# GNN layers on one core: SyncE fetches two tiles of 104 by single rows, ScalarE takes over the slabs' loads

## The chip, the cores and the metric

One core of one Trainium2 chip. The number is device time of one execution in microseconds (us), as the median of several runs. Engines: TensorE (PE, its weight loads PEld), VectorE (DVE), ScalarE (ACT), GpSimd (POOL), SyncE (SP). SP computes nothing here; it issues transfers and reads registers.

## What is computed

Two graph layers over 12,500 nodes of 96 features and 412,500 edges sorted by destination. Layer L0 is two GINE convolutions, layer L1 one message layer with batch statistics; each layer ends in a residual sum and a layer norm. Cut to what matters here:

```
def gine_conv(x, src, dst, e, W1, b1, W2, b2):        # twice
    msg = relu(x[src] + e)                             # a row of x for each edge
    h = x + segment_sum(msg, dst)
    h = relu(h @ W1 + b1)
    return relu(h @ W2 + b2)

# L1: the linear layer on [x[row], x[col], edge_feat] is split by its three parts
message = batchnorm(relu([x[row], x[col], edge_feat] @ W_msg + b_msg))
agg = segment_sum(message, col)
```

Every pass over the edges needs `table[src]`, one row of 96 floats (384 bytes) for each edge, from a table in HBM: the input rows, then `h1_rows`, then `p_rows`.

## The kernel before

There are three passes over all edges, `edge_pass("conv0")`, `("conv1")` and `("last")`, and a short `finish`. Edges are padded to S = 124 slabs of T = 26 tiles of P = 128 edges. A loop runs ITERS = 31 iterations `k`, each over V = 4 slabs `j` (104 tiles). A slab is worked on in NC_ = 7 chunks of 4 tiles (the last of 2); a chunk goes through a software pipeline that `staged` writes out for PE, ACT and DVE with lags of 0 to 4 chunks: hidden layer of the edge attributes (`ps_hid`, `conv_hid`), its product (`ps_pre`, line L1382), the sum with the gathered rows (`add_gathered`, L708), relu and a split into three bf16 parts (L649, L656, L662, L667), the sum by destination (`ps_win`, L673). In conv1 the edge statistics run beside it (`feat`, `srow`), and in conv0 and conv1 the node layers of finished nodes run beside the later iterations (`node_stages`); in `last`, from iteration START = 6 on, SP loads two tiles of node features an iteration (`load_features`, `nf_in`).

The gathered rows come in two ways. **POOL** issues one indirect DMA a tile (`gather`, L285): 128 rows by an index column of `idx[j]`. **SP** fetches what `HAND` names, here one tile of the 104 (slab 3, tile 15): it reads byte places in groups of 16 into registers (L593) and issues one 384-byte transfer a row (L597) in `fetch_rows`. The places lie in `hand_at` in HBM, made in the prologue from the source nodes (`hand_n`), and come back by iterations in `hand_i`.

Order on the engines around the change: SP's `body(k)` does for each slab `next_idx` (an index tile, after a wait for the additions of the slab that used the buffer), `slab_rows` (the attribute rows `row[r]`, two buffers, after a wait for the hidden layer of the slab two back; in conv1 also `srow`, in `last` also the row of `near` and, after a wait on `pre`, seven 32x96 blocks of `q_rows` into `w_q`), then its part of the hand tile. POOL's `gpsimd_windows` waits for the index tile, for the buffer `got[j]` to be used, and with `near=True` twice a chunk for PE (`close`: four to five chunks of `seg`, one to two of `pre`), so that it runs no further ahead. In conv0 the gathers of slabs 0 and 1 are issued in the prologue. The prologue of conv0 on SP, in order: index tiles, `dst_t`, `dst_n` (124 rows), the edge weights, the hidden weights, the hand nodes (31 rows of 128 single elements), the store of `near_b`, 19 constants.

Of the kernel before, what the change touches and what calls it, by code (L numbers as in the profile page):

```python
# [26 lines left out]
P = 128  # L27
# [8 lines left out]
LEAD = 2  # L36
# [25 lines left out]
HAND = [(V - 1, 15, ((1, 0, 48), (2, 48, 96), (3, 96, P)))]  # L62
HAND_OF = {"conv0": 1, "conv1": 1, "last": 1}
# [61 lines left out]
def staged(eng, iters, width, plan, ahead=None, start=None, side=()):  # L125
# [24 lines left out]
    phases(eng, iters, iters if start is None else start, body)  # L150
# [15 lines left out]
def gnn_kernel(nc, a, out):  # L166
# [22 lines left out]
    with ctx:  # L189
# [121 lines left out]
        class Preparation:  # L311


            def __init__(self, where):
                self.dst_i = sb("dst_i", [P, S * T], I32, where)
# [10 lines left out]
                self.near_b = sb("near_b", [S, T * P], BF16, where)  # L326
                self.hand_n = [sb(f"hand_n{h}", [ITERS, P], I32, where) for h in range(len(HAND))]

# [7 lines left out]
            def loads(self, sp, s):  # L336
# [7 lines left out]
                sp.dma_start(dst_n[:], a["dst_n"]).then_inc(s["set_near"], 16)  # L344

            def store_near(self, sp, s):
                near_b = self.near_b
                sp.wait_ge(s["set_near"], 32)
                sp.dma_start(near, near_b[:]).then_inc(early["nearout"], 16)
# [6 lines left out]
            def hand_places(self, v, sem):  # L356
                v.wait_ge(early["handin"], 16 * len(HAND))
                for n in self.hand_n:
                    v.tensor_scalar(n[:], n[:], float(4 * C), None, ALU.mult).then_inc(sem, 1)
# [5 lines left out]
            def load_cols(self, act, s):  # L365
                act.wait_ge(s["set_dst"], 16)
                act.wait_ge(s["set_near"], 32)
                act.dma_start(sums[0:C, :], a["x_cols"]).then_inc(early["cols"], 16)

            def products(self, pe, s, base_bank, count_bank):  # L370
# [4 lines left out]
                pe.matmul(count_bank, ones[:], tmp[:, 10:14], start=True, stop=True).then_inc(s["set_pe"], 1)  # L375

            def windows(self, v, s, base_bank, count_bank):
# [37 lines left out]
                v.wait_ge(s["set_near"], 16)  # L415
# [5 lines left out]
                v.tensor_copy(near_b[:], near_f[:]).then_inc(s["set_near"], 16)  # L421
# [19 lines left out]
        def edge_pass(name, table, y=None, split_edges=False, stats=False, last=False):  # L441
# [12 lines left out]
            with ExitStack() as st:  # L454
# [79 lines left out]
                if split_edges:  # L534
                    base_bank, count_bank = ps["e"][0][:, 0:S], ps["e"][0][:, S:S + 4]
                iota = ps["own"][0][:, CH * C:CH * C + P]
# [17 lines left out]
                def load_rows(sp, r, slab):  # L554
# [3 lines left out]
                    for i in range(3):  # L558
                        sp.dma_start(row[r][AT + i * n:AT + (i + 1) * n, :], src[:, at]).then_inc(s[f"row{r}"], 16)
                    if last:  # L560
                        sp.dma_start(row[r][KE:KE + 1, :], near[bass.ds(slab, 1), :]).then_inc(s[f"row{r}"], 16)
                    if stats:
                        for i in range(3):
                            n = 3 * D + 1
                            sp.dma_start(srow[r][i * n:(i + 1) * n, :], ea_parts[:, at]).then_inc(s[f"srow{r}"], 16)
# [151 lines left out]
                def prepare(v):  # L717
# [25 lines left out]
                    if split_edges:  # L743
                        go, done = chain(v, s["wcut"])
                        for i in range(2):
                            for c, (bank, at) in enumerate(cuts):
                                v.wait_ge(s["wx"], c + 1)
                                v.wait_ge(s[f"wp{i}"], c + 1)
                                v.tensor_tensor(bank, bank, w_p[i][:, at], ALU.subtract).then_inc(s[f"wrest{i}"], 1)
                        go(v.memset(w_hid1[:], 0.0))  # L750
# [14 lines left out]
                        v.wait_ge(s["const"], 16 * len(consts))  # L765
# [4 lines left out]
                        prep.hand_places(v, s["hand_made"])  # L770
# [447 lines left out]
                def sync_windows(sp):  # L1218
                    def free(sem, k, j):

                        if not opening(k) or j >= U:
                            sp.wait_ge(s[sem], Q * k + NC_ * (j - U + 1))
                            sp.nop(nofuse=True)

                    def landed(k, j):

                        sp.wait_ge(s["add"], Q * (k - 1) + NC_ * (j + 1))
                        sp.nop(nofuse=True)

                    def slab_idx(k, j):  # L1230
                        if not opening(k):
                            landed(k, j)
                        load_idx(sp, j, k * V + j)

                    def next_idx(k, j, final):

                        if j + LEAD < V:
                            if not opening(k):
                                slab_idx(k, j + LEAD)
                        elif not final:  # L1240
                            slab_idx(k + 1, j + LEAD - V)
                        elif not last:
                            landed(k + 1, j + LEAD - V)
                            load_slab_idx(sp, idx[j + LEAD - V], j + LEAD - V, following[f"idx{j + LEAD - V}"])

                    def slab_rows(k, j):
                        r = j % U
                        free("hid", k, j)
                        if stats:
                            free("f", k, j)  # L1250
                        load_rows(sp, r, k * V + j)
                        if last:
                            free("pre", k, j)
                            _, firsts = nc.values_load_multi_w_load_instructions(
                                head_i[0:1, bass.ds((k * V + j) * NC_, NC_)], engines=(mybir.EngineType.SP,), min_val=0, max_val=N - R,
                                skip_runtime_bounds_check_because="head_i is clamped where it is made")
                            for c, h in enumerate(firsts):
                                sp.dma_start(w_q[r][C:C + R, c * C:(c + 1) * C], q_rows[bass.ds(h, R), :]).then_inc(s[f"q{r}"], 16)

                    if not split_edges:  # L1260
                        for j in range(V - LEAD, V):
                            load_idx(sp, j, j)
                        for h in range(HANDS):
                            load_hand(sp, h, 0)

                    def body(k, late, final=False):
                        if split_edges:
                            load_piece(sp, k)
                            if opening(k):
                                sp.wait_ge(s["wout"], 48)  # L1270
                        for j in range(V):
                            if late and last and j % U == 0:
                                load_features(sp, (k - START) * PAIRS + j // U)
                            next_idx(k, j, final)
                            slab_rows(k, j)
                            if split_edges and opening(k) and j == 0:
                                store_hand_places(sp)
                                for h in range(HANDS):
                                    load_hand(sp, h, 0)
# [130 lines left out]
                def scalar_windows(act):  # L1410
                    plan = [(0, lambda k, q: relu_hidden(act, q, q % 2, Q * k + q, left(k, q)))]
# [9 lines left out]
                    staged(act, ITERS, Q, plan, ahead=(lambda k: copy_piece(act, k)) if split_edges else None,  # L1421
                           start=START, side=node_stages(act))
# [75 lines left out]
                def sync_general(sp):  # L1498
# [12 lines left out]
                    def body(k):  # L1511
# [4 lines left out]
                        load_rows(sp, 0, k)  # L1516
                    if split_edges:
# [145 lines left out]
                def _(sp):  # L1663
                    if split_edges:
# [8 lines left out]
                        sp.wait_ge(s["nearout"], 16)  # L1673
# [18 lines left out]
                def _(pe):  # L1692
                    if split_edges:
                        prep.products(pe, s, base_bank, count_bank)
# [308 lines left out]
```

## Time and profile before

| | us |
|---|---|
| median of 3 runs (12126.57 to 12132.76) | 12127.99 |
| span of the profiled execution | 12148.6 |
| busy in it: PE / DVE / ACT / POOL | 9509.6 / 7489.9 / 4882.2 / 9089.8 |

The profiled execution is 20.6 us longer than the median of the runs. A busy share alone does not name the bound: PE shows the most busy time and its clock is granted at 1.0 in the first pass and 0.5 in the others, but what matters is which engine never waits for another. PE, DVE and ACT each spend part of every chunk waiting; the time that POOL is not busy is in pieces of 0.3 us between two of its transfers.

### The profile page before, as it was taken

How to read it: one execution, taken by the hardware profiler on the slowest of the kernel's cores; microseconds unless marked ns; L12 is line 12 of the kernel's file. 1: busy time of each engine (PE TensorE's matmuls, PEld its weight loads, DVE VectorE, ACT ScalarE, POOL GpSimd, SP SyncE). 2: the span in 40 equal slices, each digit the busy share in tenths (PEclk: the TensorE clock that was granted, in tenths of full speed). 3: DMA queues.
4: the chain of work that ended last, by engine and by line, in shares of the span. 5: the costliest groups of instructions: out<-in, count | busy, mean ns of one | idle time of the engine just before them, and what ended most of it. 6: DMA issues, size and time to landing. Idle time of an engine off the chain costs nothing. (4 is left out here: it accounts for less than half of the span.)

```text
span 12148.6 us, 188039 instructions
## 1 busy us (share of the span) xinstructions
PE 9509.6 (78%) x34164; PEld 6792.0 (56%) x34164; DVE 7489.9 (62%) x15605; ACT 4882.2 (40%) x11020; POOL 9089.8 (75%) x9632
## 2 busy tenths in 40 slices
PE   5877777777777788899899999977777777777777
PEld 3655555555555555566666666655555555555555
DVE  5544444444444555566666666667777777777777
ACT  2333333333333344444444444444444444444444
POOL 6777777777777777777777777767777777777776
PEclk9999999999999655555555555555555555555555
DMA  3222222222222222222222222222222222222222
GB/s 93 47 48 47 48 50 48 48 50 48 48 50 48 66 51 51 53 56 57 56 56 57 56 57 55 57 52 52 52 53 54 53 53 54 53 54 53 54 53 56
DMA packets 606302, 651.29 MB, mean 54 GB/s; under 512 B 437596, under 2 KB 438201, under 8 KB 604746
## 3 DMA queue, kind: packets, MB, share of 16 engines
q0 software_dynamic: 306528, 471.44, 18.6%
q1 hardware_dynamic: 247141, 144.39, 5.0%
q10 hardware_dynamic: 51712, 27.54, 0.9%
q14 instruction: 874, 7.15, 0.2%
q8 instruction: 47, 0.77, 0.0%
HBM read 604.75 MB, written 39.45 MB: 53 GB/s over the span
## 5 line engine op out<-in xcount | busy, mean ns | idle before, releaser
L1382 PE MATMUL ps_pre<-w_e,conv_hid 97*128 97x96 f32 x12896 | 3268.0, 433 | 1162.2 <-DVE conv_part L667 1149.9
L1382 PEld LDWEIGHTS ps_pre<-w_e,conv_hid 97*128 97x128 f32 x12896 | 2874.3, 326 | 1906.7 <-issue 1303.6
L1382 PE MATMUL ps_pre<-last_w_q,last_hid 128*128 128x96 f32 x6448 | 1627.1, 432 | 1109.6 <-issue 509.4
L1382 PEld LDWEIGHTS ps_pre<-last_w_q,last_hid 128*128 128x128 f32 x6448 | 1440.2, 327 | 1497.8 <-issue 802.0
L649 ACT ACTIVATE conv_part<-ps_pre 128x384 bf16<-128x384 f32 x1736 | 817.4, 471 | 3523.9 <-DVE ps_pre L708 3516.8
L285 POOL DMA_INDIRECT early_got<-in_x_rows,early_idx x1612 | 1528.3, 948 | 523.7 <-issue 444.6
L285 POOL DMA_INDIRECT early_got<-p_rows,early_idx x1612 | 1526.2, 947 | 515.1 <-issue 448.0
L285 POOL DMA_INDIRECT early_got<-h_rows,early_idx x1612 | 1525.8, 947 | 512.6 <-issue 473.2
L673 PE MATMUL ps_win<-conv_part,conv_hot 128*112 128x288 bf16 x6448 | 1904.5, 446 | 1.4 <-DVE conv_part L667 1.3
L285 POOL DMA_INDIRECT last_got<-p_rows,early_idx x1581 | 1497.4, 947 | 482.2 <-issue 427.3
L285 POOL DMA_INDIRECT conv_got<-h_rows,early_idx x1581 | 1495.9, 946 | 482.2 <-issue 441.4
L285 POOL DMA_INDIRECT conv_got<-in_x_rows,early_idx x1581 | 1495.3, 946 | 482.1 <-issue 428.5
L708 DVE TENSOR_TENSOR ps_pre<-ps_pre,early_got 128x384 f32<-128x384 f32 x1302 | 698.7, 537 | 1645.5 <-DMA early_got<-in_x_rows,early_idx 718.0
L708 DVE TENSOR_TENSOR ps_pre<-ps_pre,conv_got 128x384 f32<-128x384 f32 x868 | 465.8, 537 | 1455.9 <-DMA conv_got<-in_x_rows,early_idx 914.6
L673 PEld LDWEIGHTS ps_win<-conv_part,conv_hot 128*112 128x112 bf16 x6448 | 1291.9, 215 | 78.9 <-DVE conv_part L667 3.3
L623 ACT ACTIVATE conv_hid<-ps_hid 96x512 f32<-96x512 f32 x1736 | 970.8, 559 | 782.0 <-PE ps_hid L610 597.1
L610 PE MATMUL ps_hid<-conv_row,w_hid 12*96 12x512 bf16 x1736 | 1085.4, 625 | 129.3 <-issue 113.9
L1458 DVE TENSOR_TENSOR conv_hot<-ps_own,rel 128x448 bf16<-128x448 f32 x1736 | 1012.7, 583 | 34.8 <-PE ps_win L673 21.9
L662 ACT CAST conv_part<-ps_pre 128x384 bf16<-128x384 f32 x1736 | 789.7, 455 | 594.7 <-DVE ps_pre L656 578.2
L673 PE MATMUL ps_win<-last_part,last_hot 128*112 128x291 bf16 x3224 | 964.0, 450 | 1.1 <-DVE last_part L667 1.0
L667 DVE TENSOR_TENSOR conv_part<-ps_pre,conv_part 128x384 bf16<-128x384 f32 x1736 | 905.3, 521 | 60.5 <-issue 52.8
L662 ACT CAST last_part<-ps_pre 128x384 bf16<-128x384 f32 x868 | 398.6, 459 | 1326.9 <-DVE ps_pre L656 1326.9
(256 smaller groups left out, 10743.7 us busy)
## 6 DMA issues: line engine op xcount, KB each, us to landing
conv_got<-in_x_rows SPq DMA_DIRECT2D x3968, 0.4 KB
conv_got<-h_rows SPq DMA_DIRECT2D x3968, 0.4 KB
last_got<-p_rows SPq DMA_DIRECT2D x3968, 0.4 KB
conv_row<-ea_parts SPq DMA_DIRECT2D x372, 84.5 KB
last_row<-ea_parts SPq DMA_DIRECT2D x372, 84.5 KB
early_got<-in_x_rows,early_idx POOLq DMA_INDIRECT x1612
early_got<-h_rows,early_idx POOLq DMA_INDIRECT x1612, 2.5
early_got<-p_rows,early_idx POOLq DMA_INDIRECT x1612
```

The costliest lines, as they stand in the source:

```text
L285: gp.indirect_dma_start(to[:, t * C:(t + 1) * C], None, table, bass.IndirectOffsetOnAxis(index[:, t:t + 1], 0)).then_inc(sem, 16)
L610: pe.matmul(ps["hid"][0][0:HC, 0:nt * P], w_hid[:], row[r][AT:AT + K, t0 * P:(t0 + nt) * P], start=True, stop=True).then_inc(s["hid"], 1)
L623: act.activation(hid[b][0:C, 0:nt * P], ps["hid"][0][0:C, 0:nt * P], ACT.Relu).then_inc(s["rhid"], 1)
L649: act.activation(part_of(q, 0, nt)[:, :, 0:C], m3, ACT.Relu).then_inc(s["part0"], 1)
L662: act.copy(part_of(q, 1, nt)[:, :, 0:C], tiles_of(ps["pre"][b], nt, C)).then_inc(s["part1"], 1)
L667: v.tensor_tensor(part_of(q, 2, nt)[:, :, 0:C], tiles_of(ps["pre"][b], nt, C), part_of(q, 1, nt)[:, :, 0:C], ALU.subtract).then_inc(s["par ...
L673: return pe.matmul(bank[0:W, 0:3 * M].rearrange("p (i c) -> p i c", i=3), hot_b[:, t * W:(t + 1) * W], parts, start=start, stop=stop)
L708: v.tensor_tensor(at, at, got[j][:, t0 * C:(t0 + nt) * C], ALU.add).then_inc(s["add"], 1)
L1382: mm = pe.matmul(ps["pre"][q % 2][:, t * C:(t + 1) * C], hid[q % 2][0:P if last else C1, t * P:(t + 1) * P], w_q[j % U][:, c * C:(c + 1) * ...
L1458: v.tensor_tensor(hot[q % 2][:, 0:nt * W].rearrange("p (t w) -> p t w", w=W), iota[:, 0:W].unsqueeze(1).to_broadcast([P, nt, W]), rel[:, b ...
```

## The change

`HAND` now names two tiles of the 104, (slab 2, tile 23) and (slab 3, tile 23), each in two halves of 64 rows, so SP fetches 64 rows in each of the four slab steps. POOL issues 102 gathers an iteration, not 103. The index tiles, attribute rows and `srow` go from SP's program to ACT's as stages of its pipeline (`next_rows` with lag 1, `next_idx` with lag 2, `next_srows` with lag 3, each once a slab). SP keeps `w_q`, `nf_in`, the pieces of the edge attributes and the rows by hand. In the prologue the hand nodes are loaded as 128 partitions of 31 elements and turned round by two transposes on PE; `dst_n` and `near` are moved as 112 and 12 rows; the constants go ahead of the store of `near`, and an index tile of the second iteration is loaded by ACT after the first slab.

```diff
-HAND = [(V - 1, 15, ((1, 0, 48), (2, 48, 96), (3, 96, P)))]
-HAND_OF = {"conv0": 1, "conv1": 1, "last": 1}
+HAND = [(2, 23, ((0, 0, 64), (1, 64, P))), (V - 1, 23, ((2, 0, 64), (3, 64, P)))]
+HAND_OF = {"conv0": 2, "conv1": 2, "last": 2}
...
-                sp.dma_start(dst_n[:], a["dst_n"]).then_inc(s["set_near"], 16)
+                for lo, hi in self.near_halves:
+                    sp.dma_start(dst_n[lo:hi, :], a["dst_n"][lo:hi, :]).then_inc(s["set_near"], 16)
...
             def load_hand_nodes(self, sp):
-                for n, (slab, t, _) in zip(self.hand_n, HAND):
-                    src = a["src_t"].rearrange("(k v) p t -> k v p t", v=V)[:, slab, :, t:t + 1]
-                    sp.dma_start(n[:].rearrange("k (p i) -> k p i", i=1), src, allow_slow_non_contiguous=True).then_inc(early["handin"], 16)
...
+                for n, (slab, t, _) in zip(self.hand_c, HAND):
+                    src = a["src_t"].rearrange("(k v) p t -> v t p k", v=V)[slab, t].unsqueeze(2)
+                    sp.dma_start(n[:].unsqueeze(2), src, allow_slow_non_contiguous=True).then_inc(early["handin"], 16)
...
                 def sync_windows(sp):
-                    def free(sem, k, j):
+                    def near_products(k, j):
 
                         if not opening(k) or j >= U:
-                            sp.wait_ge(s[sem], Q * k + NC_ * (j - U + 1))
+                            sp.wait_ge(s["pre"], Q * k + NC_ * (j - U + 1))
                             sp.nop(nofuse=True)
...
-                            next_idx(k, j, final)
-                            slab_rows(k, j)
...
+                            if last:
+                                near_products(k, j)
                             fetch_rows(sp, k, j, final)
...
                 def scalar_windows(act):
...
+                    def next_rows(k, q):
+
+                        j, c, _, _ = chunk(q)
+                        if c == NC_ - 1 and not (closing(k) and j + U >= V):
+                            act.wait_ge(s["hid"], Q * k + q + 1)
+                            act.nop(nofuse=True)
+                            load_rows(act, j % U, k * V + j + U)
...
+                        act.wait_ge(s["add"], Q * k + q + 1)
+                        act.nop(nofuse=True)
+                        if not closing(k):
+                            load_idx(act, j, (k + 1) * V + j)
...
-                    plan += [(2, lambda k, q: second_part(act, q, q % 2, Q * k + q)), (1, message)]
+                    plan += [(2, lambda k, q: second_part(act, q, q % 2, Q * k + q)), (1, message), (1, next_rows), (2, next_idx)]
+                    if stats:
+                        plan += [(3, next_srows)]
...
                         prep.load_hand_nodes(sp)
+                        for to, src in consts:
+                            sp.dma_start(to[:], src).then_inc(s["ident" if to is ident else "const"], 16)
                         prep.store_near(sp, s)
-                        for to, src in consts:
-                            sp.dma_start(to[:], src).then_inc(s["const"], 16)
```

SP, one slab step of the late iterations of `last` (the second of the four). Before:

```order
L282 DMA early_idx3<-in_src_t 128x26
...
L559 DMA last_row1<-ea_parts 13x3328 x3
L561 DMA last_row1<-near 1x3328
...
L1254 TENSOR_LOAD head_i
...
L1258 DMA last_w_q1<-q_rows 32x96
...
L593 TENSOR_LOAD hand_i0
L597 DMA last_got3<-p_rows 1x384 x16
```

The row of `w_q` stands there seven times, the last two rows three times. Now:

```order
L1251 TENSOR_LOAD head_i
L1255 ISA
L1255 DMA last_w_q1<-q_rows 32x96
...
L619 TENSOR_LOAD hand_i0
L623 DMA last_got2<-p_rows 1x384 x16
...
L598 DMA hand_i0<-hand_at 1x128
```

The index tile and the four row transfers are gone; the last pair now stands four times, in each of the four steps.

ACT, start of the loop of conv1 (hidden layer, edge features, second part, message of the running chunks). Before:

```order
L623 ACTIVATE conv1_hid0<-ps2_hid0 96x512
L629 ACTIVATE conv1_feat0<-ps2_feat0 96x512
...
L649 ACTIVATE conv1_part3<-ps2_pre1 128x2x96
L621 REGISTER_ALU
L623 ACTIVATE conv1_hid1<-ps2_hid0 96x512
L629 ACTIVATE conv1_feat1<-ps2_feat0 96x512
L662 CAST conv1_part3<-ps2_pre1 128x2x96
```

Now, from the same message row to two chunks later:

```order
L675 ACTIVATE conv1_part3<-ps2_pre1 128x2x96
L582 ISA
L582 DMA conv1_row1<-w_parts 4x3328 x3
...
L688 CAST conv1_part3<-ps2_pre1 128x2x96
...
L675 ACTIVATE conv1_part0<-ps2_pre0 128x4x96
L286 ISA
L286 DMA early_idx3<-in_src_t 128x26
...
L675 ACTIVATE conv1_part1<-ps2_pre1 128x4x96
L591 DMA conv1_row1<-ea_parts 13x3328 x3
```

Seven transfers have come in between the steps of three chunks, once a slab.

SP, prologue. Before:

```order
L1668 DMA tail_f<-in_tail 40x32
L354 DMA hand_n0<-in_src_t 31x128x1
L349 DMA near<-near_b 124x3328
L1672 DMA ident<-in_ident 128x128
L1672 DMA node_row<-in_node_row 128x128
```

Now:

```order
L1699 DMA tail_f<-in_tail 40x32
L364 DMA hand_c0<-in_src_t 128x31x1
L364 DMA hand_c1<-in_src_t 128x31x1
L1702 DMA ident<-in_ident 128x128
L1702 DMA node_row<-in_node_row 128x128
```

The store of `near` has gone behind the last of the constants.

## Rows read from the trace of the kernel before

**Rows 1.** Groups by line, POOL: line, engine, operation, names, count, busy, mean ns, idle before.

```profile
L285 POOL DMA_INDIRECT early_got<-in_x_rows,early_idx x1612 | 1528.3, 948 | 523.7 <-issue 444.6 <-PE ps_pre L1382 30.0 <-DMA early_idx<-in_src_t 29.7
```

**Rows 2.** Timeline of POOL: start, length, instruction, idle before and what ended it.

```profile
162.34 0.95 POOL L285 DMA_INDIRECT early_got<-in_x_rows,early_idx  x1 [27.32 <-DMA early_idx<-in_src_t]
...
4050.82 0.95 POOL L285 DMA_INDIRECT early_got<-h_rows,early_idx  x1 [20.95 <-issue]
...
8045.52 0.95 POOL L285 DMA_INDIRECT conv_got<-h_rows,early_idx  x1 [0.30 <-issue]
...
8082.81 0.95 POOL L285 DMA_INDIRECT early_got<-p_rows,early_idx  x1 [23.54 <-issue]
...
12079.22 0.95 POOL L285 DMA_INDIRECT last_got<-p_rows,early_idx  x1 [0.30 <-issue]
```

**Rows 3.** Timeline of SP's issues in the prologue and the first iteration of conv0.

```profile
42.86 57.31 SPq L349 DMA_DIRECT2D near<-near_b  x1
...
128.52 0.41 SPq L1296 DMA_DIRECT2D conv_e_f<-in_ea_nat  x1
...
159.78 0.37 SPq L282 DMA_DIRECT2D early_idx<-in_src_t  x1
```

**Rows 4.** Timeline of DVE and of ACT in the prologue.

```profile
38.10 2.73 DVE L417 TENSOR_SCALAR near_f<-dst_n,head_s 124x512 f32<-124x512 int32 x7 [8.33 <-DMA dst_n<-in_dst_n]
...
132.27 0.51 ACT L1310 COPY ps_e<-conv_e_f 128x416 f32<-128x416 f32 x1 [54.04 <-DMA conv_e_f<-in_ea_nat]
```

**Rows 5.** SP's waits, 200 to 4029, 4050 to 8046, 8082 to 12081: total, times, longest.

```profile
SPq L1228 <- DVE ps_pre L708: 1775.7, 120, 33.8
...
SPq L1228 <- DVE ps_pre L708: 1812.3, 122, 32.8
...
SPq L1228 <- DVE ps_pre L708: 1231.0, 120, 27.6
SPq L1223 <- PE ps_pre L1382: 5.9, 1, 5.9
```

**Rows 6.** Timeline of SP's issues in one late iteration of last.

```profile
9119.91 0.35 SPq L282 DMA_DIRECT2D early_idx<-in_src_t  x1
...
9121.77 0.23 SPq L561 DMA_DIRECT2D last_row<-near  x1
9124.04 3.33 SPq L1258 DMA_DIRECT2D last_w_q<-q_rows  x7
9128.76 18.45 SPq L597 DMA_DIRECT2D last_got<-p_rows  x48
...
9202.49 0.23 SPq L572 DMA_DIRECT2D hand_i<-hand_at  x1
```

**Rows 7.** SP's first and last issues of last, and DVE's addition of the last hand chunk.

```profile
8082.59 0.83 SPq L282 DMA_DIRECT2D early_idx<-in_src_t  x2
...
12025.12 11.95 SPq L597 DMA_DIRECT2D last_got<-p_rows  x32
...
12079.22 0.57 DVE L708 TENSOR_TENSOR ps_pre<-ps_pre,last_got 128x384 f32<-128x384 f32 x1 [1.80 <-DMA last_got<-p_rows,early_idx]
```

**Rows 8.** DVE's waits in conv1, 5000 to 8000.

```profile
DVE ps_pre L708 <- DMA conv_got<-h_rows,early_idx: 242.4, 176, 4.0
...
DVE ps_pre L708 <- DMA early_got<-h_rows,early_idx: 100.3, 94, 2.9
```

**Rows 9.** Timeline of ACT's stores in conv1, and SP's rows beside one.

```profile
6044.53 0.38 ACTq L844 DMA_DIRECT2D p_rows<-pq_out  x1
6045.00 0.43 ACTq L844 DMA_DIRECT2D q_rows<-pq_out  x1
...
5154.57 1.19 SPq L597 DMA_DIRECT2D conv_got<-h_rows  x4
...
5155.07 0.38 ACTq L844 DMA_DIRECT2D nf_rows<-nf  x1
```

**Rows 10.** POOL's waits for PE's products in conv1, 5000 to 8000.

```profile
POOL early_got L285 <- PE ps_pre L1382: 19.5, 64, 0.3
```

More of the change, by code:

```diff
@@ L122, in wait, with staged @@
         eng.wait_ge(self.sem, len(self.names) * i + self.names.index(name) + 1)
-def staged(eng, iters, width, plan, ahead=None, start=None, side=()):
+def staged(eng, iters, width, plan, ahead=None, start=None, side=(), final=False):
     parts = V // U
@@ L149, in body @@
                     stage(k - 1, q - lag + width)
-    phases(eng, iters, iters if start is None else start, body)
+    start = iters if start is None else start
+    if final:
+        phases(eng, iters - 1, start, body)
+        body(iters - 1, 2)
+    else:
+        phases(eng, iters, start, body)
     for place, stage in side:
@@ L314, in __init__ @@
             def __init__(self, where):
+                even = S // 16 * 16
+                self.near_halves = [(lo, hi) for lo, hi in ((0, even), (even, S)) if lo < hi]
                 self.dst_i = sb("dst_i", [P, S * T], I32, where)
@@ L326, in __init__ @@
                 self.near_b = sb("near_b", [S, T * P], BF16, where)
+                self.hand_c = [sb(f"hand_c{h}", [P, ITERS], I32, where) for h in range(len(HAND))]
+                self.hand_f = [sb(f"hand_f{h}", [P, ITERS], F32, where) for h in range(len(HAND))]
                 self.hand_n = [sb(f"hand_n{h}", [ITERS, P], I32, where) for h in range(len(HAND))]
@@ L535, in edge_pass @@
                     base_bank, count_bank = ps["e"][0][:, 0:S], ps["e"][0][:, S:S + 4]
+                    hand_banks = [ps["e"][0][0:ITERS, 4 + (h + 1) * P:4 + (h + 2) * P] for h in range(len(HAND))]
                 iota = ps["own"][0][:, CH * C:CH * C + P]
@@ L558, in load_rows, with load_srows @@
                     for i in range(3):
-                        sp.dma_start(row[r][AT + i * n:AT + (i + 1) * n, :], src[:, at]).then_inc(s[f"row{r}"], 16)
+                        eng.dma_start(row[r][AT + i * n:AT + (i + 1) * n, :], src[:, at]).then_inc(s[f"row{r}"], 16)
                     if last:
-                        sp.dma_start(row[r][KE:KE + 1, :], near[bass.ds(slab, 1), :]).then_inc(s[f"row{r}"], 16)
+                        eng.dma_start(row[r][KE:KE + 1, :], near[bass.ds(slab, 1), :]).then_inc(s[f"row{r}"], 16)
+                def load_srows(eng, r, slab):
+                    at = bass.ds(slab * (T * P), T * P)
                     if stats:
@@ L1230, in slab_idx @@
[L1230 to L1264, printed above, removed]
+                        _, firsts = nc.values_load_multi_w_load_instructions(
+                            head_i[0:1, bass.ds((k * V + j) * NC_, NC_)], engines=(mybir.EngineType.SP,), min_val=0, max_val=N - R,
+                            skip_runtime_bounds_check_because="head_i is clamped where it is made")
@@ L1266, in body @@
+                        for c, h in enumerate(firsts):
+                            sp.dma_start(w_q[j % U][C:C + R, c * C:(c + 1) * C], q_rows[bass.ds(h, R), :]).then_inc(s[f"q{j % U}"], 16)
+                    if split_edges:
+                        store_hand_places(sp)
+                    for h in range(HANDS):
+                        load_hand(sp, h, 0)
                     def body(k, late, final=False):
@@ L1410, in scalar_windows, with closing, next_srows, next_idx @@
                 def scalar_windows(act):
+                    def closing(k):
+                        return isinstance(k, int) and k == ITERS - 1
+                    def next_rows(k, q):
[4 more added lines that the diff above has]
+                            load_rows(act, j % U, k * V + j + U)
+                    def next_srows(k, q):
+                        j, c, _, _ = chunk(q)
+                        if c == NC_ - 1 and not (closing(k) and j + U >= V):
+                            act.wait_ge(s["f"], Q * k + q + 1)
+                            act.nop(nofuse=True)
+                            load_srows(act, j % U, k * V + j + U)
+                    def next_idx(k, q):
+                        j, c, _, _ = chunk(q)
+                        if c < NC_ - 1:
+                            return
+                        act.wait_ge(s["add"], Q * k + q + 1)
+                        act.nop(nofuse=True)
+                        if not closing(k):
+                            load_idx(act, j, (k + 1) * V + j)
+                        elif not last and j < V - 1:
+                            load_slab_idx(act, idx[j], j, following[f"idx{j}"])
+                    if split_edges:
+                        act.wait_ge(s["wout"], 48)
+                        act.nop(nofuse=True)
+                    else:
+                        load_idx(act, V - 1, V - 1)
+                    for r in range(U):
+                        load_rows(act, r, r)
+                        load_srows(act, r, r)
                     plan = [(0, lambda k, q: relu_hidden(act, q, q % 2, Q * k + q, left(k, q)))]
@@ L1516, in body @@
                         load_rows(sp, 0, k)
+                        load_srows(sp, 0, k)
                     if split_edges:
```

54 lines of the change are left out of this document (28 added, 26 removed).

## The prediction

> **What bounds the kernel now.** I read the groups by line first, for POOL. Each of its six groups of gathers looks like the one shown: 948 ns busy and 524 us idle over 1612 gathers, of which most is "issue", that is, no wait for anything that the profile shows [rows 1]. The reader is to see that (1528.3 + 523.7) / 1612 = 1.27 us is the whole price of a gather. The timeline of POOL then shows it without gaps: in conv1 the first gather starts at 4050.82 and the last of the pass's 3193 at 8045.52, so 3994.7 / 3192 = 1.2515 us each; in last from 8082.81 to 12079.22, 1.2520 us each [rows 2]. An iteration of 103 gathers is 129.0 us, and 93 of these are the kernel. POOL waits at three places that count: 27.32 us for an index tile in conv0, and 20.95 and 23.54 us at the two changes of pass [rows 2]. So POOL is the bound, and PE, DVE and ACT follow it.
>
> The second thing to read is how much room SP has, from its own waits: 1775.7 us in conv0, 1812.3 us in conv1, 1231.0 us in last [rows 5]. Over 31 iterations that is 57, 58 and 40 us of each 129.
>
> **Step 1, the gathers.** One of 103 gathers an iteration goes away: 31 x 1.2515 = 38.8 us a pass, 116 us in three passes if POOL stays the bound. An iteration would be 127.7 us.
>
> **Step 2, the stall in conv0.** The index tile that POOL waits for is issued by SP at 159.78 [rows 3], 27.5 us after ACT's first copy of the loop at 132.27 [rows 4], which is about one slab of the chain. That copy had waited 54.04 us for the piece that SP loads at 128.52, and SP was late because the store of `near` held it from 42.86 for 57.31 us and 19 constants came behind [rows 3]. With the constants ahead of the store the two no longer follow each other, and the loads that held the queue are spread: the hand nodes go over 128 partitions, not 31, and DVE's wait of 8.33 us for the 124 rows of `dst_n` [rows 4] should shrink as well. POOL was ready at 162.34 - 27.32 = 135.0. The tile is in time if the loop starts before about 100 (a slab of 27.5 us, a lag of two chunks, the landing of 2.2 us from issue to gather). Taking off the 57.31 us puts it at 75; DVE's own work in the prologue makes it rather 85. I take the whole 27.3 us off; the bounds are 0 and 27.3.
>
> The Trainium skill, page "DMA: Bandwidth & Descriptors", section "Why a DMA increments its semaphore by 16 and not by 1", says that a transfer from SP or ACT runs on the largest number of engines up to 16 that divides its slowest dimension: 1 for 31 partitions, 4 for 124, 16 for 112 and 128. By that rule the hand nodes ran on one engine and blocked the store, and the stall goes; the trace's 57.31 us for one issue agrees.
>
> **Step 3, SP in conv0 and conv1.** Rows by hand cost what the late iteration shows: from the end of the seven `w_q` transfers (9124.04 + 3.33 = 9127.37) to the end of 48 rows (9128.76 + 18.45 = 9147.21) are 19.84 us, waits passed and register reads included [rows 6]. That is 0.413 us a row, 52.9 us for 128, and 0.5 us for the second list of places. The loads that leave SP give back in last 2.4 us a slab: 9119.91 to 9122.00 and the two waits around them [rows 6], 9.6 us an iteration; less in conv0, more in conv1. In conv0 SP then needs 53 us more, less some 7 us of loads, of 57 us that it waits; in conv1 53 less some 13, of 58. Both fit in 127.7 us, so the two passes stay with POOL.
>
> **Step 4, SP in last.** Here they do not fit. SP waits 40 us an iteration, gets 9.6 us back and takes on 53.4: 3.8 us too much for 129.0, 5.1 us too much for POOL's 127.7. There is nothing else on SP to shrink: the seven `w_q` transfers and the register read before them stay in every step. SP's waits are all met by then, so it runs through, and the pass lasts as long as SP's own work. It issues its first transfer at 8082.59 and its last ends at 12025.12 + 11.95 = 12037.07 [rows 7]: 3954.5 us, less 1231.0 + 5.9 us of waits [rows 5] is 2718 us of own work. Minus 31 x 9.6 = 298, plus 31 x 53.4 = 1655: 4075 us. The last rows by hand are then out 4075 us after 8082.6, at 12158, and land about 2 us later; the chunk that needs them is the last but one of the kernel's edges, and DVE added that chunk at 12079.22 before [rows 7]. So last ends 81 us later than before, in place of 39 earlier. The early iterations, which load no `nf_in`, have a little slack of their own; that is in the sum, which is over the whole pass.
>
> The bounds of this term: if each row by hand costs only the spacing inside a group (1.19 us for four rows, 0.30 us each [rows 9]), 128 rows are 38 us, SP needs 129.0 - 40 - 9.6 + 38.9 = 118 us an iteration, and last gains POOL's 38.8 us. If register reads and branches cost more in a body without waits, say 1 us an iteration, it loses 112. I take 81: 0.413 us comes from the very place, with reads and waits in it.
>
> **Step 5, ACT.** In conv1 ACT issues seven transfers a slab. Two stores of it start 0.47 us apart [rows 9], so 28 transfers are 13.2 us an iteration, in the order of the chain. Against that stands the time in which the chain waits for POOL: from 5000 to 8000 DVE waited 242.4 + 100.3 us for gathered rows [rows 8], 14.7 us for each of 23.3 iterations. If all of ACT's time went into the chain, the chain would still keep up on average. But POOL may lead PE by a few chunks only, and the slack is not even over an iteration, so some of it will stop POOL. Between 0 and 13 us an iteration I take 0.5 us over the 23 iterations that carry node layers: 12 us, near the end at which ACT's waits cover it. Conv0 has four transfers a slab and no node layers of this weight: 0. In last SP is slower than ACT's delays: 0.
>
> **The sum.** 12148.6 - 27.3 - 38.8 (conv0) - 38.8 + 12 (conv1) + 81 (last) = 12136.7. The profiled execution stood 20.6 us above the median of the runs; so 12116 us, 0.1% less. A change of less than 0.2%, 24 us here, is about what a measurement cannot tell from none.
>
> **The rivals.** *SP keeps up in last.* Then last gains 38.8 as well: 12136.7 - 81 - 38.8 = 12017, 11996 as a median. For it: SP still waits 40 us an iteration. Against it: it needs 5.1 us an iteration less than a sum whose parts are all seen in this pass.
>
> *ACT's transfers hold POOL.* Slower than before: the chain of conv1 falls behind at the start of each iteration, where a slab's transfers and the node layers meet, and POOL stands at its waits for `seg` and `pre`. It decides from 1.8 us an iteration in both of the first passes (62 x 1.8 = 112 instead of 12). At 2.5 us I get 12116 - 12 + 155 = 12259. Against it: where a wait of POOL in conv1 is put down to PE, it is 0.3 us long at most, the ordinary spacing of two gathers [rows 10].
>
> *SP and ACT stand in each other's way when they issue.* 20 transfers of ACT an iteration in last times 0.38 us [rows 9] is 7.6 us more on SP, 236 us: 12352. Against it: four rows by hand took 1.19 us while a store of ACT was issued at 5155.07 [rows 9], as fast as any. The Trainium skill, page "Perfetto Trace Analysis", section "Per-instruction lifecycle", says that the descriptor generator is shared by two sequencers and locked while one uses it; by that rule these waits would come, and the trace does not agree so far.
>
> *The stall in conv0 stays.* 12143, no change to be measured. The prologue has many parts, and one late piece is enough.
>
> **Chances.** The sum as it stands 0.60, with a range of its own from 12085 to 12150; SP keeps up, wholly or in part, 0.14; ACT holds POOL 0.14; SP and ACT collide 0.04; the stall stays 0.08. The range from 12065 to 12170 holds the first and the last and a part of the second and third, 0.78. Faster by over 0.2% (below 12104): the second, and 0.17 that comes out of the first's 0.60: 0.31. Slower (above 12152): the third, the fourth and 0.02 out of the first: 0.20. Within 0.2%: 0.49.
>
> **What the profile after would show.** Step 1: 9486 gathers, 1.25 us apart in conv0 and conv1, whose first to last gather take some 3957 us each. Step 2: no idle time of over 1 us at the 104th gather. Step 4: in last SP has no waits left after the first iterations, its iteration is near 132 us, DVE's additions wait for the row transfers, and POOL stands at its waits for PE for some 4 us an iteration. If SP still waits in last, step 4 is wrong; if POOL waits for PE in conv1 by more than 1 us an iteration, step 5.

## The result, and the profile after

The changed kernel takes 12161.24 us as the median of nine runs (12158.43 to 12164.29), the kernel before 12132.76 beside it (12126.57 to 12136.65). The ratio is 1.0025, with a 95% interval from 1.0016 to 1.0035: a quarter of a per cent slower. The forecast was 12116 us, 0.1% faster. The profiled execution after has a span of 12159.4 us, which is what its runs take.

I look first at where POOL waits, since POOL was the bound. Timeline of POOL in the changed kernel (start, length, instruction, idle before it and what ended it), which answers to [rows 2]:

```profile
417.93 0.94 POOL L289 DMA_INDIRECT early_got<-in_x_rows,early_idx  x1 [29.91 <-PE ps_win L699]
441.53 0.94 POOL L289 DMA_INDIRECT early_got<-in_x_rows,early_idx  x1 [16.40 <-PE ps_pre L1372]
...
4020.27 0.94 POOL L289 DMA_INDIRECT early_got<-h_rows,early_idx  x1 [20.81 <-issue]
...
8008.92 0.95 POOL L289 DMA_INDIRECT early_got<-p_rows,early_idx  x1 [22.46 <-issue]
...
9065.58 0.94 POOL L289 DMA_INDIRECT early_got<-p_rows,early_idx  x1 [5.06 <-PE ps_pre L1372]
...
12089.00 0.95 POOL L289 DMA_INDIRECT last_got<-p_rows,early_idx  x1 [0.30 <-issue]
```

The stall of 27.32 us ahead of the 104th gather is gone. In its place stand two that were not there, 29.91 and 16.40 us, at the first gathers of iteration 3, where POOL's waits for PE (`close`) begin. In last, a stall of some 5 us has come up once an iteration. In the groups by line (columns as in [rows 1]) it has 152.3 us of waits for `ps_pre` in the group of `p_rows`, and conv0's share is in the group of `in_x_rows`:

```profile
L289 POOL DMA_INDIRECT early_got<-in_x_rows,early_idx x1612 | 1524.3, 946 | 539.5 <-issue 450.2 <-PE ps_win L699 46.7 <-PE ps_pre L1372 38.7
L289 POOL DMA_INDIRECT early_got<-p_rows,early_idx x1612 | 1521.1, 944 | 634.4 <-issue 460.5 <-PE ps_pre L1372 152.3 <-PE ps_win L699 19.2
```

Who is behind it is seen from SP. Its waits in the changed kernel in 450 to 4000, then in 4030 to 8000 (total, times, longest), against [rows 5]; from 8010 to 12095 it waits for nothing at all:

```profile
SPq L615 <- DVE ps_pre L734: 376.6, 25, 19.1
...
SPq L615 <- DVE ps_pre L734: 490.7, 28, 20.4
```

And SP's issues in one late iteration of last, against [rows 6], with the first and the last issues of the pass, against [rows 7]:

```profile
8008.44 0.61 SPq L598 DMA_DIRECT2D hand_i<-hand_at  x2
...
9116.47 0.23 SPq L598 DMA_DIRECT2D hand_i<-hand_at  x1
9117.03 0.40 SPq L877 DMA_DIRECT2D nf_in<-nf_rows  x1
9119.53 3.33 SPq L1255 DMA_DIRECT2D last_w_q<-q_rows  x7
9124.15 25.00 SPq L623 DMA_DIRECT2D last_got<-p_rows  x64
9151.24 3.32 SPq L1255 DMA_DIRECT2D last_w_q<-q_rows  x7
...
12065.09 24.75 SPq L623 DMA_DIRECT2D last_got<-p_rows  x64
```

One slab step without other loads lasts from 9119.53 to 9151.24, 31.7 us. Four of them, two loads of `nf_in`, two of places and the loop's branch make the 132 us an iteration at which last now runs. DVE's waits in 9000 to 12000 tell by which of SP's transfers the chain is held; in the kernel before, nothing of SP's is in this list (second profile, see below):

```profile
DVE last_w_q L1509 <- DMA last_w_q<-q_rows: 330.4, 90, 5.6
DVE ps_pre L734 <- PE ps_pre L1372: 193.6, 401, 0.8
DVE ps_pre L734 <- DMA last_got<-p_rows: 70.8, 23, 3.5
```

The first 450 us of conv0 show the same thing in another place. Timeline of SP in the changed kernel (the other rows of these iterations are left out), against [rows 3]:

```profile
10.99 24.26 SPq L364 DMA_DIRECT2D hand_c<-in_src_t  x2
35.28 28.39 SPq L1702 DMA_DIRECT2D ident<-in_ident  x1
...
87.34 0.87 SPq L359 DMA_DIRECT2D near<-near_b  x2
...
98.59 0.41 SPq L1286 DMA_DIRECT2D conv_e_f<-in_ea_nat  x1
100.52 51.92 SPq L623 DMA_DIRECT2D conv_got<-in_x_rows  x128
...
154.10 51.35 SPq L623 DMA_DIRECT2D conv_got<-in_x_rows  x128
...
209.73 51.25 SPq L623 DMA_DIRECT2D conv_got<-in_x_rows  x128
...
321.79 52.05 SPq L623 DMA_DIRECT2D conv_got<-in_x_rows  x128
```

The loop of ACT answers to [rows 4] (timeline of ACT in the changed kernel):

```profile
101.29 0.51 ACT L1300 COPY ps_e<-conv_e_f 128x416 f32<-128x416 f32 x1 [29.56 <-DMA conv_e_f<-in_ea_nat]
```

It starts 31 us earlier. From there SP's iterations are 109.2 and 112.1 us apart (209.73 - 100.52, 321.79 - 209.73), without a wait. DVE, which adds the gathered rows, follows them, as its timeline shows at the chunk with the last hand rows of iterations 0, 1 and 2:

```profile
206.55 0.57 DVE L734 TENSOR_TENSOR ps_pre<-ps_pre,conv_got 128x384 f32<-128x384 f32 x1 [16.10 <-DMA conv_got<-in_x_rows]
...
315.24 0.57 DVE L734 TENSOR_TENSOR ps_pre<-ps_pre,conv_got 128x384 f32<-128x384 f32 x1 [7.44 <-DMA conv_got<-in_x_rows]
...
427.85 0.57 DVE L734 TENSOR_TENSOR ps_pre<-ps_pre,conv_got 128x384 f32<-128x384 f32 x1 [9.45 <-DMA conv_got<-in_x_rows]
```

These waits end when SP's rows land. SP's lateness reaches the chain by a second way too: the piece of the edge attributes, which SP loads between two iterations, keeps ACT's copy waiting, and DVE behind it. DVE's waits in 218 to 445, two iterations of the changed kernel:

```profile
DVE ps_pre L734 <- DMA conv_got<-in_x_rows: 16.9, 2, 9.4
DVE conv_e_p L1309 <- ACT ps_e L1300: 15.1, 2, 7.5
```

Together that is 16 us an iteration; in the second profile of before (235 to 431) there is no wait of the first kind, and 2.3 us of the second. In the kernel before, the chain went at its own pace here: DVE's last addition of an iteration came at 234.03, 331.95 and 429.87, 97.9 us apart (second profile of before, timeline of DVE):

```profile
234.03 0.37 DVE L708 TENSOR_TENSOR ps_pre<-ps_pre,conv_got 128x192 f32<-128x192 f32 x1 [0.26 <-PE ps_pre L1382]
...
331.95 0.37 DVE L708 TENSOR_TENSOR ps_pre<-ps_pre,conv_got 128x192 f32<-128x192 f32 x1 [0.26 <-PE ps_pre L1382]
...
429.87 0.37 DVE L708 TENSOR_TENSOR ps_pre<-ps_pre,conv_got 128x192 f32<-128x192 f32 x1 [0.26 <-PE ps_pre L1382]
```

How much room SP had in these iterations is in the trace of before, where its waits in 235 to 431, two iterations, are (the same line in both profiles):

```profile
SPq L1228 <- DVE ps_pre L708: 60.7, 8, 25.4
```

That is 30 us an iteration, and the change asks 46 of it (53 for the rows, less 7 for the loads that leave). That is the point to see. At the start of conv0 POOL is ahead by its gathers in the prologue, and the chain is not paced by POOL's 127.7 us but runs at 98 to catch up. SP's 111 us fit into the one and not into the other.

### The profile page after: what moved, and what is told of

Read it like the earlier page. It is cut to its first block and busy times, and to the rows that moved or that the text cites. A ratio compares the mean times of both kernels' runs of the same rounds, so it can differ in the third digit from the quotient of the medians.

```text
span 12159.4 us, 212600 instructions
## 1 busy us (share of the span) xinstructions
PE 9503.1 (78%) x34166; PEld 6792.8 (56%) x34166; DVE 7497.0 (62%) x15608; ACT 4907.7 (40%) x11020; POOL 8978.6 (74%) x9539
## 5 line engine op out<-in xcount | busy, mean ns | idle before, releaser
L289 POOL DMA_INDIRECT last_got<-p_rows,early_idx x1550 | 1462.3, 943 | 485.6 <-issue 428.0
L289 POOL DMA_INDIRECT conv_got<-h_rows,early_idx x1550 | 1462.7, 944 | 472.7 <-issue 415.1
L289 POOL DMA_INDIRECT conv_got<-in_x_rows,early_idx x1550 | 1462.5, 944 | 472.7 <-issue 419.6
L721 DVE BATCH_NORM_STATS2 conv_parts<-conv_feat 96x6 f32<-96x512 f32 x868 | 564.8, 651 | 632.6 <-ACT conv_feat L655 627.5
```

The lines of the kernel that those rows point to most:

```text
L289: gp.indirect_dma_start(to[:, t * C:(t + 1) * C], None, table, bass.IndirectOffsetOnAxis(index[:, t:t + 1], 0)).then_inc(sem, 16)
L721: v.bn_stats(parts[:, c * 6:(c + 1) * 6], feat[b][:, 0:nt * P]).then_inc(s["bn"], 1)
```

## The experiments

All times below are medians beside runs of the kernel before on the same chip (12131.5 us for the first four, 12128.8 for the others). The stretches, in us, are taken from the traces: from a pass's first gather to that of the next, and in last to the end of the span.

| kernel | conv0 | conv1 | last to end | span |
|---|---|---|---|---|
| before, first profile | 4048.0 | 4032.0 | 4065.8 | 12148.6 |
| before, second profile | 4041.3 | 4022.5 | 4057.9 | 12124.4 |
| after | 4017.5 | 3988.7 | 4150.5 | 12159.4 |
| last pass with one tile | 4016.1 | 3988.1 | 4056.4 | 12063.3 |
| POOL's waits from iteration 7 | 3971.0 | 3989.7 | 4149.8 | 12113.2 |
| 32 places a read | 4005.5 | 3988.0 | 4052.0 | 12048.2 |
| one tile in all passes | 4010.3 | 4026.2 | 4056.7 | 12095.9 |
| 32 places, waits from 7 | 3970.8 | 3987.7 | 4054.8 | 12016.1 |
| the same, `nf_in` on ACT | 3972.2 | 3990.0 | 4019.0 | 11984.1 |
| after, `near` stored first | 4013.9 | 3989.0 | 4150.8 | 12156.5 |

**The kernel before, a second profile.** No edit.

> The kernel before, unchanged, for a second profiled execution. The changed kernel's profile is 10.8 us longer than the first profile of before, but its timed runs are 28.5 us longer. If the first profile of before was an unusually long execution, this one has a span near 12130 us and one stretch (I look at the gathers' spacing in each pass and at the stall ahead of the 104th gather) is some 16 us shorter; if a profile of before is longer than its timed runs each time, it is again near 12148 us.

Measured: one run of 12126.21 us, span 12124.4. The stall is the same, and the whole difference lies in the spacing of the gathers. Timeline of POOL:

```profile
162.71 0.94 POOL L285 DMA_INDIRECT early_got<-in_x_rows,early_idx  x1 [27.60 <-DMA early_idx<-in_src_t]
...
4043.99 0.94 POOL L285 DMA_INDIRECT early_got<-h_rows,early_idx  x1 [20.61 <-issue]
...
8030.54 0.95 POOL L285 DMA_INDIRECT conv_got<-h_rows,early_idx  x1 [0.30 <-issue]
```

(8030.54 - 4043.99) / 3192 = 1.2489 us a gather, against 1.2515 in the same pass of the first profile [rows 2]. Over 9579 gathers 0.0026 us is 25 us, so the first profile was a long execution, though not by one shorter stretch as I expected: every gather was a little longer. What a changed kernel saves must be counted against the second. A pass that SP bounds should get nothing of these 25 us back; that is an argument, not a measurement.

**One tile in the last pass.**

```diff
-HAND_OF = {"conv0": 2, "conv1": 2, "last": 2}
+HAND_OF = {"conv0": 2, "conv1": 2, "last": 1}
```

> The changed kernel with one tile by single rows in the last pass, two in the other passes. My theory (SP's own work of 132 us an iteration is what last lasts): from last's first gather to the end it goes from 4150 us back to that of the kernel before, 4066 us, POOL waits no longer than 1 us inside the pass, and the whole is 12161 - 84 = 12077 us, within 10. Rival (ACT's 20 transfers an iteration, now in the chain, are what holds last): last keeps most of its 85 us, and the whole stays above 12130 us.

Measured: 12065.75 us, ratio to before 0.9946 (0.9932 to 0.9959). Last goes from 4150.5 to 4056.4, 94 us, and POOL waits 0.3 us at most in it. That is 10 us more than expected, since the expectation took last of before from its first, longer profile (4066). ACT's 20 transfers an iteration are still there, so they are not what held last. SP has its room again (its waits in 8008 to 11995):

```profile
SPq L1250 <- PE ps_pre L1372: 1405.0, 91, 26.8
SPq L876 <- DVEq L1028: 84.2, 24, 5.8
```

**POOL's waits for PE from iteration 7 of conv0.**

```diff
-                NEAR = 3
+                NEAR = 7
```

> The changed kernel with POOL's waits for PE beginning at iteration 7 of conv0 instead of 3. My theory: the 46.3 us of POOL's stalls at iteration 3 come because the chain, which has to catch up on a lead of 75 us, goes at SP's 111 us an iteration and not at its own 98, and is still 53 us behind when these waits begin. With the waits later the chain catches up within iterations 3 to 6 (17 us in each), no gather waits, and the whole is 12161 - 46 = 12115 us, within 6. Rival (POOL's lead has to be paid somewhere): the stall moves to iteration 7 or to a wait for the gathered rows' buffers, and the whole stays within 10 us of 12161.

Measured: 12115.38 us, ratio 0.9987 (0.9978 to 0.9996), as the theory says. Conv0 is 46.5 us shorter and the other passes are as they were. POOL's longest wait in 100 to 960 is the ordinary spacing:

```profile
POOL early_got L289 <- issue: 107.4, 352, 0.3
POOL conv_got L289 <- issue: 98.8, 324, 0.3
...
POOL early_got L289 <- PE ps_pre L1372: 0.6, 2, 0.3
```

DVE's last addition of an iteration comes 65.8 us behind POOL's last gather of that iteration in iteration 1, then 50.6, 35.6, 21.7 and 7.6: some 15 us less each time, POOL's 127 minus SP's 112. So the chain does catch up without any stall, if nothing makes POOL wait for it before that.

**32 places a read.**

```diff
-BATCH = 16
+BATCH = 32
```

> The changed kernel with 32 places read into registers at a time, not 16: SP reads 4 times an iteration instead of 8, at 1.23 us each in the profile after; the 128 transfers stay. My theory (SP's own work decides last and the catching up of conv0): if a read of 32 takes 1.2 to 1.8 us, SP saves 2.6 to 4.9 us an iteration, last goes from 132 to 127.7 to 129.4 us an iteration, 80 to 130 us less, and conv0's stall at iteration 3 shrinks by 8 to 15 us: the whole is 12020 to 12075 us. Rival (the transfers themselves, their queue or their landing, are the limit): nothing moves by more than 15 us. If a read of 32 takes twice as long as one of 16, nothing moves either, and the reads' own length in the trace tells that.

Measured: 12050.27 us, ratio 0.9933 (0.9919 to 0.9946). My count of reads in this expectation was wrong by half: two tiles are 256 rows an iteration, so the reads go from 16 to 8. The groups of the line that reads, of the changed kernel and then of this one (min, median and max of one, in ns):

```profile
L619 SPq TENSOR_LOAD <-hand_i x1488: 973/1229/1723, 99.3 to 12083.5; - x186
```

```profile
L619 SPq TENSOR_LOAD <-hand_i x744: 1866/2119/2384, 97.7 to 11963.0; - x186
```

By the medians 16 x 1.229 - 8 x 2.119 is 2.7 us an iteration. That lies in the expected 2.6 to 4.9 by luck only: there are twice as many reads as I counted, and a read of 32 takes longer than the 1.2 to 1.8 us that I allowed. Last falls by 98.5 us, 3.2 an iteration, to 129 us an iteration, and conv0's two stalls shrink from 46.3 to 34.2 us (timeline of POOL, 32 places):

```profile
408.57 0.94 POOL L289 DMA_INDIRECT early_got<-in_x_rows,early_idx  x1 [20.40 <-PE ps_win L699]
429.51 0.94 POOL L289 DMA_INDIRECT early_got<-in_x_rows,early_idx  x1 [13.76 <-PE ps_pre L1372]
```

Nothing but SP's reads was touched, and both places answer. The queue and the landing of the transfers, which are as many as before, are not the limit; what they cost SP to issue stays part of its program.

**One tile in all passes.** What is left of the change is the prologue and ACT's loads.

```diff
-HAND_OF = {"conv0": 2, "conv1": 2, "last": 2}
+HAND_OF = {"conv0": 1, "conv1": 1, "last": 1}
```

> The changed kernel with one tile by single rows in all three passes, so that only the prologue and ACT's loads are left of the change. My theory (the prologue starts the chain some 31 us earlier, and ACT's loads cost nothing that the end sees): with SP's one tile the chain catches up at its own 98 us an iteration, POOL's stalls in conv0 are 8 us in all at most, where the second profile of before has 27.6 and 2.1, conv1 and last stay within 5 us of before: 12131 - 25 = 12106 us, within 7. Rival (the loads on ACT cost the chain what the prologue gains): 12125 us or more, with POOL waiting for PE inside conv1 or last.

Measured: 12097.99 us, ratio 0.9974 (0.9964 to 0.9985). Conv0 is 31.0 us shorter than in the second profile of before, and no wait of POOL from 100 to 600 is over 0.3 us: the prologue's gain is real when SP leaves the chain alone. The whole is 8 us below the 12106 expected, which allowed for 7. Conv1 is 3.7 us longer, last 1.2 us shorter. The 3.7 us are not seen to be the price of ACT's loads: no wait of POOL in conv1 is over 0.3 us, and the gathers stand 1.2502 us apart against 1.2489, a smaller difference than that between the two profiles of before. So ACT's loads cost conv1 4 us at most, and last nothing.

**Both remedies.** 32 places a read, and `NEAR = 7`.

> The changed kernel with 32 places a read and POOL's waits for PE from iteration 7 of conv0 on. My theory (the two places are apart): the two stalls of conv0 that are left with 32 places, 20.4 and 13.8 us, go, and last keeps what it won: 12050 - 34 = 12016 us, within 6. Rival (what conv0 gains comes back later): above 12035 us.

Measured: 12018.06 us, ratio 0.9908 (0.9892 to 0.9923). What 32 places had left of conv0's stalls goes as well, and last keeps what it won. In last POOL still waits up to 3.0 us an iteration, because SP needs 129.0 us.

**Node features on ACT as well.**

```diff
-                        return [(3, add_features)] if eng is nc.vector else []
+                        return {nc.vector: [(3, add_features)], nc.scalar: [(1, lambda i: load_features(nc.scalar, i))]}.get(eng, [])
...
-                            if late and last and j % U == 0:
-                                load_features(sp, (k - START) * PAIRS + j // U)
```

> The kernel of the run e5_both with the two loads of node features an iteration of last on ACT instead of SP. My theory (SP's own work is still 129.0 us an iteration in last against POOL's 127.4): each load with its wait is 0.65 us on SP, so SP needs 127.7 and last is 25 to 33 us shorter: 12016 - 29 = 11987 us, within 8. Rival (at this point something else holds last, or ACT's two transfers hold the chain): 12010 us or more.

Measured: 11983.21 us, ratio 0.9878 (0.9863 to 0.9894), 1.2% shorter than before. Last is 35.8 us shorter than without the edit, a little more than the 25 to 33 expected. POOL's waits for PE in it (7970 to 11920) are now these, 0.9 us at most, so all three passes run at POOL's pace of 102 gathers:

```profile
POOL early_got L289 <- PE ps_win L699: 37.8, 124, 0.3
POOL last_got L289 <- PE ps_pre L1366: 32.6, 107, 0.3
POOL early_got L289 <- PE ps_pre L1366: 28.6, 92, 0.9
```

SP still waits for nothing in this stretch. Its own work has come down to POOL's pace and no further.

**The store of `near` ahead of the constants.**

```diff
-                        for to, src in consts:
-                            sp.dma_start(to[:], src).then_inc(s["ident" if to is ident else "const"], 16)
                         prep.store_near(sp, s)
+                        for to, src in consts:
+                            sp.dma_start(to[:], src).then_inc(s["ident" if to is ident else "const"], 16)
```

> The changed kernel with the store of near ahead of the constants in SP's prologue, as before the change; the hand nodes are still loaded over 128 partitions. If the load of the hand nodes over 31 partitions was what blocked the store in the kernel before, the store's two issues take 1 to 30 us here (what is left of the wait behind the hand nodes, which the identity bears now: 28.4 us), the constants follow, the loop starts within 5 us of 101 us and the whole stays at 12161 us, within 8. Rival (the store is blocked by whatever stands ahead of it): it takes over 45 us, the loop starts 20 us later or more, and so does the end.

Measured: one run of 12158.32 us, span 12156.5. Timeline of SP:

```profile
11.34 21.38 SPq L364 DMA_DIRECT2D hand_c<-in_src_t  x2
35.36 28.74 SPq L359 DMA_DIRECT2D near<-near_b  x2
64.14 0.36 SPq L1703 DMA_DIRECT2D ident<-in_ident  x1
...
94.66 0.41 SPq L1286 DMA_DIRECT2D conv_e_f<-in_ea_nat  x1
```

The order of store and constants hardly matters: ACT's first copy comes at 98.10, against 101.29, and the time is within 3 us of the changed kernel's. Whatever comes behind the hand nodes waits some 28 us, here the store, in the changed kernel the identity (28.39). In the kernel before it was the store, 57.31 us [rows 3]. This run alone does not say whether the hand nodes held it there, or the store its own 124 rows, which now go as 112 and 12. What SP's queue (q1) moved in 43 to 100 us in the trace of before settles that (packets, MB, share of 16 engines):

```profile
q1 hardware_dynamic: 3476, 0.01, 3.6%
```

The store is 0.8 MB, and next to nothing of it had gone; the packets are of some 4 bytes, as the hand nodes' single elements are. So it was the hand nodes.

## Why the prediction was wrong, step by step

Against the second profile of before, the changed kernel is 23.8 us shorter in conv0, where I had 66.1 (steps 1 and 2), 33.8 shorter in conv1, where I had 26.8 (steps 1 and 5), and 92.6 longer in last, where I had 81 (step 4). The errors are +42.3, -7.0 and +11.6, in all 46.9 us. The base that I took, 12128, lies 1.8 us above that execution's 12126.2. The difference is the 45.2 us between 12116 and 12161.2. That 12161.2 lies between 12065 and 12170 says little for the sum: the range was wide, and the direction is the wrong one.

**Step 1** holds: an iteration of 102 gathers at 1.249 us is 127.4 us, and conv1 (1.2503 us a gather) and the repaired kernels run within 0.2 us of it.

**Step 2 failed**, and it alone turns the forecast round. "I take the whole 27.3 us off" counted the stall that goes and not the one that comes. The sign that I named for this step, no idle time at the 104th gather, came true all the same: the loss stands 203 gathers further on. The loop starts 31 us earlier, though not at 75 or 85 but at 101.29, and the index tile is in time. But from there the chain goes at 111 us an iteration, not 98, and when POOL's waits begin at iteration 3, the chain is still some 53 us behind POOL (DVE's last addition of iteration 2 at 440.79, POOL's last gather of it at 388.0). POOL stands for 46.3 us. Three runs show it: waits from iteration 7 take off 46.5 us, one tile by hand has no stall at all, and a shorter read shrinks it.

The root is in **step 3**, which compared SP's work with POOL's iteration. "Both fit in 127.7 us" is right where POOL sets the pace: from 450 us on, SP still waits 376.6 us in conv0, 13 an iteration, and 490.7 in conv1. In the first three iterations of conv0 the chain sets the pace, at 98 us, and there SP had 30 us to give where the step asked for 46. [rows 5] covers the whole pass from 200 us on, and I read it as 57 us for every iteration alike.

Step 2 also had the prologue's cause only in part. The order of store and constants, which it put first, has next to no part in it; the load of the hand nodes has. The Trainium skill, page "DMA: Bandwidth & Descriptors", section "Why a DMA increments its semaphore by 16 and not by 1", gives 128 partitions 16 engines where 31 had one. The trace agrees in part: the wait behind the hand nodes fell from 57.31 to 28.39 us, while the issue of the loads themselves grew to 24.26 us. SP itself is held for about as long as before, 52.7 us. But before, SP had issued its loads by 10.9 us, waited for the near rows until 42.86 [rows 3] and was only then held; now the holding begins at 10.99, beside DVE's work. From the issue of the hand nodes to the end of the wait behind them it was 89.6 us (10.58 to 100.17) for one tile, and is 52.7 us (10.99 to 63.67) for two. No run changes the number of partitions alone, so its part in this is argued and not shown. How much of the holding is the loads' own price stays open too: in 35.3 to 63.7 us, while the identity waits, SP's queue moves 3524 packets of 0.01 MB in all, but ACT's queue moves 4.51 MB and takes 73.4% of the DMA engines' time.

**Step 4** was right in mechanism and nearly in size. From its first issue in last to its last SP takes 12065.09 + 24.75 - 8008.44 = 4081.4 us; I had 4075. Of the error of 11.6 us that is 6.4; the pass of before is 7.9 us shorter in the second profile than in the one I took. The -2.7 us that remain lie at the two ends of the pass and were not traced further. One detail missed: DVE waits mostly for `w_q` (330.4 us), not for the hand rows (70.8), since SP is late with whatever comes next in its order. The rival that SP keeps up asked for 5.1 us an iteration less than the sum; the run with the node features on ACT is near that case: there SP goes through last in 3936.9 us (7964.86 to 11901.76), also without a wait, 4.7 an iteration less than 4081.4.

**Step 5** was too dear. I took 12 us for ACT's loads in conv1; at most it is 3.7 us with one tile by hand and 38.7 - 33.8 = 4.9 with two, and the slightly wider spacing of the gathers makes up most of either. POOL's waits for PE in it are 1.3 us at most.

**The conversion to runs** cost more than I knew. I took 20.6 us off for a profile that was longer than the runs. That excess was in the gathers, so by the argument above it goes with POOL-bound time, and the third of the kernel that SP bounds does not get it back. That is the 7.9 us in step 4's error.

Of the rivals, that the stall in conv0 stays came nearest, though by another mechanism than a late piece of the prologue. ACT holding POOL, and SP and ACT in each other's way, did not come. 64 rows by hand take 25.00 us in last after, 0.391 a row with reads, and 48 took 18.45 before [rows 6], 0.384, though ACT now issues 20 transfers an iteration; over 256 rows the difference is under 2 us. The Trainium skill, page "Perfetto Trace Analysis", section "Per-instruction lifecycle", has the sequencers wait for a descriptor generator that they share; by that rule SP would have waited up to 20 x 0.38 = 7.6 us an iteration [rows 9], and this trace does not agree.

What is left open: why one execution of the same program has 1.2515 us a gather and another 1.2489.

## What to carry to other kernels

Compare an engine's free time with the pace of what it serves in each stretch: at the start of a pass a chain may be catching up at its own, faster pace, and a helper that fits in the steady state is then the bound. When work moves to an engine that issues serially, count its whole program for an iteration, and look first for its fixed costs (register reads, small loads): here 4.7 us of 132 decided between a last pass that loses 92.6 us and one that wins 39. And a wait that keeps a producer close to its consumer can turn a lag that would have vanished by itself into lost time.

## What the runs showed of the hardware

The register read that feeds the row transfers costs 1.229 us for 16 places and 2.119 for 32 (medians), so most of it goes with the number of places and reading more at once saves about 0.34 us a pair. Behind loads of single 4-byte elements the next transfer in the same queue waited 28.39 us when it was the identity, 28.74 when it was the store, and 57.31 in the kernel before, with a load of ACT's on the same DMA engines for a part of that time. And two profiled executions of one program can differ by 24 us out of 12,130 with the same stalls, only by the length of each indirect gather's step.
